# A fused attention and feed-forward kernel: the second split moved into the next batch, a new order, a longer ring and no filling matmuls

### What does this kernel compute?

```python
x = x + attention(layernorm(x))      # 8 heads of 16; time and part bias; causal in time; softmax over 768 keys
t = tokens(x)                        # 768 x 128 for each batch
n = layernorm(t)
probs = softmax(n @ Wg)              # 8 logits
top_p = the two largest, divided by their sum
for i in range(2):
    w_in = n * top_p[..., i:i+1]
    h = gelu(einsum('btd,edf->ebtf', w_in, W1) + b1)   # all 8 experts, 512 wide, exact gelu
    t = t + einsum('ebtf,efd->btd', h, W2) + b2_sum
```

### Which lines change?

- The second split of batch b (`("split", 1)`) is run at slot 15.5 of the attention of batch b+1, which is within the feed-forward of batch b; its rows lie in a buffer of their own, `xn_last`. The round of batch 0 leaves it out, and a round after the last batch holds it alone.
- The attention's slots begin at -16.5 instead of -6.5; the first split stands at 54.5 instead of 60.
- The ring has 13 entries instead of 10, the lag is 5 instead of 4. Room comes from `mixed` (now in `z`), `outt` (now in `res`) and a smaller `val`, in which two heads share the ones.
- While batch 0 is in its feed-forward, the next attention's slots are squeezed into it (`squeezed`), with an order of first layers of its own; so has the last batch (`FIRSTS_LAST`).
- `idle` and its three calls are gone.

```diff
-LAG = 4
-RING = 10
-FIRSTS = (2, 2, 1, 0, 1, 3, 0, 1, 2, 1, 2, 0, 2, 0, 2, 1, 0, 1, 1, 2, 0, 0, 0, 0, 0, 0, 0, 2, 3, 3, 0, 0,
-          1, 2, 1, 2, 2, 1, 0, 1, 3, 1, 0, 0, 0, 0, 2, 2, 3, 0, 1, 3, 1, 0, 0, 1, 0, 1, 0, 0, 0, 2, 0, 2)
-AT = {("stats", 0): -6.5, ("seed", 0): -5.0, ("root", 0): -5.0, ("scale", 0): -3.5, ("turn", 0): 0, ("query", 0): 0.5,
-      ("key", 0): 1.0, ("value", 0): 2.0, ("rows", 0): 16.5, ("mix", 0): 28.0, ("sums", 0): 32.5, ("divide", 0): 34.0,
-      ("rows", 1): 40.0, ("mix", 1): 46.5, ("sums", 1): 48.0, ("divide", 1): 51.0, ("project", 0): 52.0, ("project", 1): 52.0,
-      ("stats", 1): 52.0, ("turn", 1): 54.5, ("seed", 1): 54.5, ("root", 1): 56.0, ("gate", 0): 57.0, ("weigh", 0): 60.0,
-      ("split", 0): 60.0, ("split", 1): 60.0}
...
-SCORES_AT = ((19.5, 21.0, 22.5, 22.5, 23.5, 24.0, 24.0, 24.5, 24.5, 25.5, 25.5, 26.5),
-             (43.0, 43.5, 44.5, 44.5, 45.0, 45.0, 45.0, 45.5, 45.5, 45.5, 45.5, 45.5))
+LAG = 5
+FIRST_LAG = 5
+KNOTS = ((-4.950000000000001, 3.0), (9.5, 9.5))
...
+RESIDUAL_AT = 14
+RING = 13
+FIRSTS = (2, 1, 1, 2, 2, 0, 1, 3, 1, 0, 2, 2, 0, 1, 2, 1, 0, 0, 0, 0, 0, 1, 2, 3, 1, 1, 1, 1, 1, 3, 1, 3,
+          0, 0, 0, 0, 0, 0, 2, 2, 3, 3, 1, 1, 0, 2, 0, 1, 1, 0, 0, 0, 0, 0, 0, 0, 0, 0, 2, 0, 2, 1, 2, 1, 1)
+AT = {("stats", 0): -16.5, ("seed", 0): -12.5, ("root", 0): -10.0, ("scale", 0): -7.0, ("turn", 0): -6.5, ("query", 0): -4.0,
+      ("key", 0): -4.0, ("value", 0): -2.5, ("rows", 0): 13.5, ("split", 1): 15.5, ("mix", 0): 23.0, ("sums", 0): 31.0,
+      ("rows", 1): 31.0, ("divide", 0): 31.5, ("mix", 1): 38.5, ("sums", 1): 40.0, ("divide", 1): 41.0, ("project", 0): 41.5,
+      ("project", 1): 42.0, ("stats", 1): 43.0, ("seed", 1): 43.5, ("turn", 1): 45.0, ("root", 1): 45.0, ("gate", 0): 47.0,
+      ("weigh", 0): 54.0, ("split", 0): 54.5}
...
+SCORES_AT = ((17.0, 17.5, 18.5, 18.5, 19.0, 19.0, 19.0, 20.0, 20.0, 20.0, 20.5, 21.0),
+             (32.5, 34.5, 34.5, 35.0, 35.5, 35.5, 36.0, 37.0, 37.0, 37.0, 37.5, 38.0))
...
+def squeezed(slot):
+    x0, y0 = PLAN[0][0], 0.0
+    for x, y in KNOTS:
+        if slot < x:
+            return int(2 * (y0 + (slot - x0) * (y - y0) / (x - x0))) / 2
+        x0, y0 = x, y
+    return slot
...
         def rounds(...):
+            def run(r, step, a):
+                due = r.b > 0 if (step, a) == ("split", 1) else r.b < BATCHES
+                if due:
+                    attention(r, step, a)
+                elif skipped and (step, a) in WIDE and WIDE[step, a] <= WIDE["split", 1]:
+                    skipped(r, step, a)
...
 ScalarE, "scores":
+                    if hh == 0 and part == 0 and (g == 1 or r.b > 0):
+                        n = WIDE["divide", 1 - g]
+                        act.wait_ge(wide_free[n % 2], r.at(WPB, n // 2 + 1 - (WPB if g == 0 else 0)))
...
 TensorE, "scores":
                     g, hh, part = a
-                    if hh == 0 and part == 0:
-                        idle(w[:, 0:P], 3)
...
-                    if hh == 0 and part == 1:
-                        idle(acc[:, CT:CT + P], 5, start=False)
...
 TensorE, "split":
-                    if a == 0:
-                        idle(w[:, 0:P], 8)
-                    pe.wait_ge(xn_ready, r.at(4, 3 + a))
+                    pe.wait_ge(weighed, Round(r.b - a).at(2, 1 + a))
...
 TensorE, first layer of a chunk:
-                    pe.wait_ge(*taken(r, "split", c))
+                    pe.wait_ge(*taken(Round(r.b + c), "split", c))
```

More of the change, by code:

```diff
@@ L38 @@
-MAXIMA_AT = ((7.0, 7.5, 8.0, 8.5, 9.5, 10.0, 10.5, 12.0, 13.0, 13.5, 15.0, 15.0),
-             (27.0, 27.5, 28.5, 29.0, 31.5, 32.0, 32.5, 33.5, 36.0, 36.0, 36.5, 37.5))
-SCORES_AT = ((19.5, 21.0, 22.5, 22.5, 23.5, 24.0, 24.0, 24.5, 24.5, 25.5, 25.5, 26.5),
-             (43.0, 43.5, 44.5, 44.5, 45.0, 45.0, 45.0, 45.5, 45.5, 45.5, 45.5, 45.5))
+LAG = 5
+FIRST_LAG = 5
+KNOTS = ((-4.950000000000001, 3.0), (9.5, 9.5))
+FIRSTS_ALONE = (2, 1, 1, 2, 2, 0, 2, 3, 1, 0, 1, 2, 0, 1, 2, 1, 0, 0, 0, 0, 0, 1, 2, 3, 1, 1, 1, 1, 1, 3, 1, 3,
+          0, 0, 0, 0, 0, 0, 2, 2, 3, 3, 1, 1, 0, 2, 0, 1, 1, 0, 0, 0, 0, 0, 0, 0, 0, 2, 0, 2, 1, 2, 1, 1)
@@ new lines @@
+FIRSTS_LAST = (1, 1, 1, 1, 1, 1, 1, 1, 1, 1, 1, 1, 1, 1, 1, 1, 1, 1, 1, 1, 1, 1, 1, 1, 1, 1, 1, 1, 1, 1, 1, 1,
+          1, 1, 1, 1, 1, 1, 1, 1, 1, 1, 1, 1, 1, 1, 1, 1, 1, 1, 1, 1, 1, 1, 1, 1, 1, 1, 1, 0, 0, 0, 0, 0)
+RESIDUAL_AT = 14
+RING = 13
+FIRSTS = (2, 1, 1, 2, 2, 0, 1, 3, 1, 0, 2, 2, 0, 1, 2, 1, 0, 0, 0, 0, 0, 1, 2, 3, 1, 1, 1, 1, 1, 3, 1, 3,
+          0, 0, 0, 0, 0, 0, 2, 2, 3, 3, 1, 1, 0, 2, 0, 1, 1, 0, 0, 0, 0, 0, 0, 0, 0, 2, 0, 2, 1, 2, 1, 1)
+AT = {("stats", 0): -16.5, ("seed", 0): -12.5, ("root", 0): -10.0, ("scale", 0): -7.0, ("turn", 0): -6.5, ("query", 0): -4.0,
[3 more added lines that the diff above has]
+      ("weigh", 0): 54.0, ("split", 0): 54.5}
@@ L42 @@
+MAXIMA_AT = ((1.0, 1.5, 2.5, 3.5, 4.0, 5.0, 7.0, 7.5, 7.5, 10.0, 11.0, 12.0),
+             (22.0, 22.0, 22.5, 23.0, 23.5, 23.5, 24.5, 26.0, 27.5, 28.5, 30.0, 30.5))
+SCORES_AT = ((17.0, 17.5, 18.5, 18.5, 19.0, 19.0, 19.0, 20.0, 20.0, 20.0, 20.5, 21.0),
+             (32.5, 34.5, 34.5, 35.0, 35.5, 35.5, 36.0, 37.0, 37.0, 37.0, 37.5, 38.0))
 QCOLS = 512
@@ L96 @@
 assert sum(FIRSTS) == UNITS
+assert sum(FIRSTS_ALONE) + FIRST_LAG == UNITS + LAG and sum(FIRSTS_LAST) + LAG == UNITS
 def places(count):
@@ L161, in build @@
         halves = sb("halves", [P, 4, TOK])
-        mixed = sb("mixed", [P, TOK])
         recip = sb("recip", [P, TILES, GH])
         mixed_n = [act_t, halves[:, 1, :]]
-        val = sb("val", [P, TILES, HEADS, 2 * HD])
+        val = sb("val", [P, TILES, HEADS // 2, 3 * HD])
         stack = sb("stack", [P, HEADS * QW + GH * TOK], F32R)
@@ L188, in build @@
         ratio_b = sb("ratio_b", [P, TOK])
+        xn_last = sb("xn_last", [P, HT, C])
         res = sb("res", [P, TILES, C])
@@ L199, in build @@
         z_flat = z[:, :, :].rearrange("p g c -> p (g c)")
+        mixed = z[:, 0, 0:TOK]
         t_rows = z_flat[:, 0:TIMES * HEADS]
@@ L242, in build @@
         xn_ready = sem("xn_ready")
+        weighed = sem("weighed")
         high_ready = sem("high_ready")
@@ L262, in build, with rounds @@
         block = ctx.enter_context(nc.Block())
-        def rounds(eng, attention, unit, after, prepare=None):
+        def rounds(eng, attention, unit, after, prepare=None, skipped=None):
             first = Round(0)
+            def run(r, step, a):
[4 more added lines that the diff above has]
+                    skipped(r, step, a)
             for _, step, a in PLAN:
-                attention(first, step, a)
+                run(first, step, a)
                 if prepare:
                     prepare(first, step, a)
[L276 to L279, removed]
+            for m in range(FIRST_LAG):
                 unit(first, m)
@@ L284, in steps @@
                     for r, start in ((following, 0), (ahead, UNITS)):
[L285 to L289, removed]
+                        for slot, step, a in PLAN:
+                            at = squeezed(slot) if r.b == 1 else slot + start
+                            if lo <= at < hi and r.b <= BATCHES:
+                                run(r, step, a)
+                m, firsts = LAG, FIRSTS
+                if this.b == 0:
+                    m, firsts = FIRST_LAG, FIRSTS_ALONE
+                elif this.b + 1 == BATCHES:
+                    firsts = FIRSTS_LAST
                 for k in range(UNITS):
                     steps(k, k + 0.5)
-                    for _ in range(FIRSTS[k]):
+                    for _ in range(firsts[k]):
                         if m < UNITS:
                             unit(this, m)
-                        elif following:
+                        elif following.b < BATCHES:
                             unit(following, m - UNITS)
@@ L302, in rounds @@
             for b in range(BATCHES):
-                slots(Round(b), Round(b + 1) if b + 1 < BATCHES else None, Round(b + 2) if b + 2 < BATCHES else None)
+                slots(Round(b), Round(b + 1), Round(b + 2))
         def wide_at(r, step, a):
@@ L357, in prepare @@
                     for h in range(HEADS):
-                        c = h % GH
-                        sp.dma_start(wo_pad[32 * c:32 * c + HD, h // GH, :], Wo[h * HD:(h + 1) * HD, :]).then_inc(wo_loaded, 16)
+                        row = 32 * (h % GH) + HD * (h % 2)
+                        sp.dma_start(wo_pad[row:row + HD, h // GH, :], Wo[h * HD:(h + 1) * HD, :]).then_inc(wo_loaded, 16)
                 elif (step, a) == ("mix", 1):
@@ L410, in after @@
                         sp.dma_start(dst[:, c * HT:(c + 1) * HT, :],
-                                     outt[tl * PARTS:(tl + 1) * PARTS, :, :]).then_inc(out_stored, 16)
+                                     res[tl * PARTS:(tl + 1) * PARTS, c * HT:(c + 1) * HT, :]).then_inc(out_stored, 16)
             sp.sem_inc(out_stored, 16)
@@ L431, in _ @@
                 done += 1
```

(55 more changed lines are left out.)

5 lines of the change are left out of this document (2 added, 3 removed).

### What does the profiler show before the change?

How to read it: one execution, slowest core, us unless ns; L and a number is a source line. 1 busy time by engine, 2 the same in 40 slices (tenths; PEclk the granted TensorE clock), 3 DMA queues, 4 the chain that set the end, 5 groups by cost and what they waited for, 6 DMA issues and landing times.

```text
span 2373.6 us, 48113 instructions
## 1 busy us (share of the span) xinstructions
PE 2212.2 (93%) x18213; PEld 2028.0 (85%) x18213; DVE 1309.2 (55%) x3191; ACT 1615.2 (68%) x2730; POOL 1063.1 (45%) x1051
## 2 busy tenths in 40 slices
PE   3779999999999999999998999999999999999998
PEld 2569898898988889898997988889898898988898
DVE  6246454755546466454755546466454755546453
ACT  2447677576776757677576776857677576776876
POOL 5124344443445344344443444344344443444366
PEclk7789999999999999999999999999999999999999
DMA  3412030220402212030220402212030220402200
GB/s 47 92 31 38 8 46 13 36 30 11 51 9 32 30 29 38 8 48 12 36 30 11 52 11 30 30 29 37 8 48 12 36 30 11 52 11 30 30 5 8
DMA packets 68528, 68.68 MB, mean 29 GB/s; under 512 B 20286, under 2 KB 53962, under 8 KB 68298
## 3 DMA queue, kind: packets, MB, share of 16 engines
q1 hardware_dynamic: 67634, 65.34, 19.4%
q10 hardware_dynamic: 664, 0.27, 0.0%
HBM read 10.83 MB, written 6.29 MB: 7 GB/s over the span
## 4 chain that ended last, share of the span: by engine, by line
PE 67%; DVE 17%; ACT 9%; issue 5%; POOL 1%; SPq 1%; DMA 0%; ACTq 0%; DVEq 0%; POOLq 0%
PE acc L925 20%; DVE maxes L682 7%; PE zps L914 6%; PE wide L857 6%; ACT z L535 6%; PE zps L916 6%; PE zps L915 6%; PE wide L845 5%; PE wide L828 4%; DVE h L745 3%; PE wide L871 2%; PE wide L879 2%; PE wide L864 2%; PE acc L902 2%; PE wide L811 1%
## 5 line engine op out<-in xcount | busy, mean ns | idle before, releaser
L469 POOL TENSOR_TENSOR h<-h 128x384 f32<-128x384 f32 x1024 | 1022.3, 1008 | 1236.3 <-ACT h L561 1225.6
L560 ACT ACTIVATE h<-zps,b_col 128x384 f32<-128x384 f32 x1024 | 591.6, 578 | 405.6 <-DVE h L745 346.7
L745 DVE TENSOR_TENSOR h<-zps,ratio_b 128x384 f32<-128x384 f32 x1024 | 542.3, 552 | 539.7 <-PE zps L916 528.5
L925 PE MATMUL acc<-w,h 128*128 128x128 f32 x6144 | 821.2, 277 | 0.2 <-DVE outt L754 0.2
L925 PEld LDWEIGHTS acc<-w,h 128*128 128x128 f32 x6144 | 800.5, 193 | 3.8 <-issue 0.5
L561 ACT ACTIVATE h<-h,b_col 128x384 f32<-128x384 f32 x1024 | 621.4, 607 | 0.0
L682 DVE TENSOR_REDUCE maxes<-wide 128x1 f32<-128x128 f32 (+5 forms) x768 | 430.2, 615 | 295.1 <-PE wide L828 293.6
L914 PE MATMUL zps<-x_hi,w_lo 128*128 128x384 f32 x1024 | 388.6, 379 | 11.5 <-ACT h L560 10.2
L535 ACT ACTIVATE z<-wide 128x896 f32<-128x896 f32 (+2 forms) x384 | 335.1, 916 | 33.9 <-PE wide L845 25.9
L915 PE MATMUL zps<-x_lo,w_hi 128*128 128x384 f32 x1024 | 347.9, 340 | 0.0
L916 PE MATMUL zps<-x_hi,w_hi 128*128 128x384 f32 x1024 | 347.1, 339 | 0.0
(11 more groups left out here) (99 smaller groups left out, 1469.3 us busy)
## 6 DMA issues: line engine op xcount, KB each, us to landing
stack<-halves SPq DMA_DIRECT2D x384, 96.0 KB, 3.1
stack<-halves SPq DMA_DIRECT2D x384, 24.0 KB, 2.6
out_dram<-outt SPq DMA_DIRECT2D x256, 24.0 KB, 1.6
x_in<-in_x SPq DMA_DIRECT2D x124, 48.0 KB, 2.4
stack<-max_rows SPq DMA_DIRECT2D x128, 3.0 KB
stack<-max_rows SPq DMA_DIRECT2D x128, 1.5 KB
w<-in_L_ffn_W SPq DMA_DIRECT2D x8, 256.0 KB, 4.0
stack<-z SPq DMA_DIRECT2D x2, 180.0 KB
```

Of the source, the lines that this page charges most:

```text
L469: pool.tensor_tensor(h1[:, PLACE[m], :], h0[:, m % 2, :], h1[:, PLACE[m], :], ALU.add).then_inc(hsum_ready, 1)
L560: act.activation(h0[:, m % 2, :], zps[BANK[m]][:, 0:CT], ACT.Gelu, bias=b1_col[:, j:j + 1]).then_inc(h0_ready, 1)
L745: vec.tensor_tensor(h1[:, PLACE[m], :], zps[BANK[m]][:, 0:CT], ratio_b[:, c * CT:(c + 1) * CT], ALU.mult).then_inc(z1_ready, 1)
L925: ins = pe.matmul(acc[:, n * P:(n + 1) * P], h1[:, PLACE[k], n * P:(n + 1) * P], w2[:, j, :], start=(j == 0 and n == 0), stop=(j == UNITS_ ...
```

### What were the times without the change?

| | |
|---|---|
| median of 3 runs | 2374.73 us (2370.79 to 2376.21) |
| the profiled execution, its own time | 2375.36 us |
| its span | 2373.6 us |
| TensorE matmuls busy | 2212.2 us, 93% |
| ScalarE busy | 1615.2 us, 68% |
| VectorE busy | 1309.2 us, 55% |
| GpSimd busy | 1063.1 us, 45% |
| chain that ended last | TensorE 67%, VectorE 17%, ScalarE 9%, issue 5% |

### What did the forecast say?

TensorE was taken to bound the kernel from the second batch on. Saving 6.4 + 3.6 - 3 = 7 us a batch, 105 us over 15 batches, gave 2375 - 105 + 5 = 2275 us, range 2205 to 2355.

### What happened to the run time?

The kernel now needs 5.0% less time.

The changed kernel takes 2256.78 us (2255.96 to 2257.55), the kernel before beside it 2375.47 us; the ratio is 0.9503, 95% interval 0.9486 to 0.9519. The profiled execution has a span of 2255.2 us against 2373.6 us.

What follows compares the result with a forecast made beforehand.

Steps and rivals of the forecast that it cites:

- The second split: The second of each batch's two splits: it only moves, with no gain counted for it.
- The direction, the place and the bound: From the second batch on TensorE bounds the kernel; only its work and waits count; chance 0.86 of faster.
- The filling: Filling matmuls in the score groups (4.3 us) and ahead of the first split (2.1 us) go: 6.4 us a batch.
- The wait at the split: TensorE's wait for the weighted rows ahead of the split, 3.6 us a batch, should go, as VectorE weighs early.
- The sum: Net per batch 6.4 + 3.6 - 3 = 7 us, over 15 batches 105 us.
- The waits at the scores: Given back per batch: about 2 us as visible waits, 1 us as group one's scores wait for group zero's division.
- That needs the ring of 13: Ahead of the split, TensorE consuming stored ring entries while VectorE reaches the weighing early needs 13 entries; no separate size.
- The strongest way to the other side: Without filling the granted clock falls to 0.92; 130 us of matmuls become 140, ending near 2400 us; slower had chance 0.10.

### Why was the prediction right, and where its sum was not?

**The main cause.** The kernel takes 2256.78 us instead of 2375.47 because each of the steady batches takes 133.86 us instead of 142.35. With the filling (matmuls whose results nobody reads) put back into the changed kernel a batch takes 136.1 us: so 6.2 of the 8.5 us come from the new order with its deeper ring, and 2.3 from leaving the filling out. These shares depend on which is taken first: out of the kernel before, the filling is worth -0.5 us a batch, and the order then 9.0.

What the order does is to end a stall of TensorE ahead of the first split, the transposes of the weighted rows that the next first layers read. In the kernel before, VectorE did 4.5 us of the next batch's statistics and roots between the gate (the experts' logits) and the weighing (the rows scaled by the experts' shares); TensorE had no stored second layers left, waited 3.6 us, and ran at half clock, 1.2 GHz, for 3 to 7 us about the end of the wait. In the changed kernel the gate stands 7.5 slots (second layers) ahead of the split instead of 3, the roots stand behind the weighing, and the ring holds second layers that TensorE runs meanwhile: the wait is 0.65 us, and no stretch of the steady part runs at half clock. With the filling in both kernels, the order takes 3.7 us of idle time and 2.5 us of busy time from a batch; the wait of 3.6 us, and the some 2.0 us that the half clock costs by an estimate from its stretches, account for nearly all of this.

Undoing it confirms a part. In the changed kernel, without filling, putting the gate back close to the split costs 1.6 us a batch, and the roots ahead of the weighing another 2.0, with a wait of 3.5 us and half clock at seven of ten waits. These 3.6 us have to be held against the 9.0 that the order is worth without filling; the other 5.4 were not isolated by a run. By the trace of the old order without filling they lie in the longer wait at the split (5.5 us there), in the waits for exponentials (3.1 us instead of 1.1) and in the half clock (89 of 1400 us).

**The direction, the place and the bound: right.** The prediction said that TensorE bounds each batch from the second on, and that only its work and its waits count. The whole gain lies in the steady part; the start (17.8 us later) and the end (17.4 us shorter) cancel. The prediction counted 7 us a batch over 15 batches; measured are 8.5 over 14.

**The filling: too large a term.** The prediction took 6.4 us a batch for it and gave 2 us back as waits, so 4.4 net. Run by run the filling lasts 6.28 us, and the waits that came back are 2.0 us, as forecast. But leaving it out made TensorE's busy time only 4.3 us a batch shorter, since the runs overlap their neighbours and the score matmuls take 0.5 us longer without them. So its worth was 2.3 us in the new order, and in the old order less than nothing: the kernel before without filling took 2386.66 us, 0.5% more. The duration of a run of filling is not the time that goes with it; the expectation that putting it back would cost 75 to 95 us made the same mistake a second time (25 us measured).

**The wait at the split: right in place, incomplete in cause, short of the clock.** The prediction took 3.6 us for it, because no first layer is issued from slot 49 to 57 (the list as printed has a zero too many; it is 49 to 56), so that VectorE comes to the weighing early while TensorE has stored work. The trace shows both. But with this gap left as it is, moving only the gate and the roots back brings the wait to 3.5 us again: what counts is the distance of the gate and what stands in VectorE's queue, which the prediction did not name. No run closes the gap alone. Of the wait 0.65 us stayed, and 1.6 us of new waits came, for the scaled rows that the next attention turns (1.0) and for `x_lo`, a part of the first layers' input (0.6). The sum also left out that the matmuls at the old wait ran at half clock, some 2 us a batch.

**The sum: near by luck.** Net, the prediction had 4.4 us for the filling, where 2.3 were measured, and 2.6 for the order (3.6 less 1 for a new wait at the scores), where 6.2 were measured. The two errors, 2.1 us too much and 3.6 us too little, partly cancelled; that is how the forecast of 2275 us came within 18 us.

**The waits at the scores: wrong in place.** The prediction gave back 2 us for exponentials and 1 us for the division of group zero, for which group one's exponentials now wait. Without filling TensorE's wait for exponentials is 1.1 us a batch, with it 0.7; the 2.0 us that came back lie more at the split, at `x_lo` and at the turn. The wait for the division is 0.3 us a batch, on ScalarE.

**"That needs the ring of 13": right, for a reason not seen.** The prediction tied the ring to the weighing. With a ring of ten, and the first layers delayed to fit it, the kernel took 2444.85 us, 188 us more, but the wait at the split was only 2.1 us; 9 us a batch were waited for exponentials, and 133 of 1400 us ran at half clock. With three units fewer in store, that order issues first layers, and so Gelu calls, among the scores, and ScalarE loads its tables twice more in each batch. With the ring of 13 and only the first layers around the second score group delayed the kernel took 2347.78 us, half of that loss. Nor did one step of the order help by itself: moving VectorE's statistics and roots behind the weighing in the kernel before, with its ring of ten, made it 2440.82 us, because the wait only moved to the first layers. Other orders for a ring of ten, and the deeper ring in the old order, were not run.

**The second split: worth nothing by itself.** The prediction said that it "only moves". With it back at the end of the batch the changed kernel took 2260.62 us, no measurable difference.

**The strongest way to the other side: did not come, but it exists.** It was a lower granted clock without filling, near 2400 us. In the changed kernel the clock is 1.00 in the steady part without any filling, and no wait there is longer than 1.0 us. In the old order the same removal made the wait at the split 5.5 us, the clock 0.97 (89 of 1400 us at half clock instead of 44), and the kernel slower, 2386.66 us. The Trainium skill, "TensorE: Matmul & The Clock Gate", section "What's actually happening", says that the gate passes either half or all of the pulses. The trace agrees: behind the old wait the granted clock is 0.50 and the transposes start 0.21 us apart, in the changed kernel it is 1.00 and they start 0.11 us apart.

### What carries over to other kernels?

Price filling not by its duration: where it stands, ask what the engine would wait for without it, and at which clock it would run behind that wait; here leaving out 6.28 us of filling was worth 2.3 us in one order and less than nothing in the other. Where TensorE waits, look at the granted clock behind the wait too: here some 2.0 us were lost to it besides a wait of 3.6 us. Where several in-order engines must do a bundle of work that another engine waits for, look at what stands in their queues between the cause and the result, and store enough finished work to run through the bundle. Ring depth, distance and queue order hang together: here one step of the order, or the order with a ring of ten, made the kernel slower than before (2440.82 and 2444.85 us). Keep calls that need different ScalarE tables in unbroken groups, and count the table loads of a new order before trusting it.

### What did the runs show of the hardware that was not expected?

A change between exponential and Gelu cost ScalarE one load of 1.28 us and nothing that can be seen beside it: the last Gelu ends at 1130.59 us, the load runs from 1130.61, the exponential starts at 1131.90. The Trainium skill, "ScalarE: Activation LUTs", section "What ACT_TABLE_LOAD costs", gives about 1283 ns for the load, which the trace confirms, and about 1380 ns for a drain, which does not show here; by the measurement a change costs 1.3 us of ScalarE's time.

The half clock does not always begin where the wait ends, and does not come with every wait of the same length. In the kernel before all ten waits at the split between 500 and 1900 us last 3.6 us, and each has its stretch at half clock. In one batch it begins at 1145.2 us, before the wait ends at 1146.5. In another it begins at 722.0 us, where the wait ended at 720.5, so that the transposes (273 to 287 ns on average) are all but over by then, and the layers behind them run slowly:

```profile
723.00:724.00 1.00, 1.00 (x6) 1.00 (x5) 1.00 (x4) 0.06 (x1) 0.00 (x0) 0.50 0.00 0
```

With the gate late and the roots ahead of the weighing in the changed kernel, three of ten waits of 3.4 to 3.8 us (they end at 1116.5, 1253.2 and 1389.9 us) have no such stretch. So the loss at such a wait varies from batch to batch, and a forecast should take it as an average.
